# Where two sets of attention masks are made and turned, and which queue fetches the position bias

## The edit

VectorE now makes only the masks of A0 ahead of it, and TensorE turns only those four tiles. The masks of A2 and A4 are made by VectorE inside A0, in the turn of its first batch, between the fourth and fifth maximum of the second batch. TensorE turns these eight tiles at the end of F0, and ScalarE copies them out. BS is read from `relb_line` by a transfer on POOL's queue that casts to bfloat16 on the way; the staging transfer, VectorE's cast and its wait are gone. TensorE waits for that transfer at the start of A2.

```diff
# sync engine
-            line = t["relb_line"]
-            skew = [bass.AP(line.tensor, 512 * a, [[1, P], [1024, H], [1, 384]]) for a in range(2)]
-            sp.dma_start(stage, skew[0]).then_inc(relb_in, 16)
             sp.dma_start(BT, skew[1]).then_inc(bt_in, 16)
# TensorE, ahead of A0
-            for k in range(3):
-                for b in range(B):
-                    n = 4 * k + b
-                    pe.wait_ge(masks_s, ONE + 3 * (b + 1))
...
-            pe.wait_ge(mt_ready, ONE + 12)
+            def turn_masks(n):
+                k, b = n // 4, n % 4
+                pe.wait_ge(masks_s, ONE + (b + 1 if k == 0 else 12))
+                if n >= 2:
+                    pe.wait_ge(mt_ready, ONE + n - 1)
+                else:
+                    pe.wait_ge(relb_sb, ONE + n + 1)
+                for kt in range(TB):
+                    for qt in range(TB):
+                        last = nc.tensor.transpose(Mb[n % 2][:, kt * S + qt * P:kt * S + qt * P + P],
+                                                   MS[:, k, b, qt, kt * P:kt * P + P], identb)
+                last.then_inc(mt_psum, 1)
+
+            for n in range(4):
+                turn_masks(n)
+            pe.wait_ge(mt_ready, ONE + 4)
# TensorE, attention(p)
                 if p == A2:
                     pe.wait_ge(bt_in, 16)
+                    pe.wait_ge(relb_in, 16)
# TensorE, behind experts(p)
+                if p == F0:
+                    for n in range(4, 12):
+                        turn_masks(n)
+                    pe.wait_ge(mt_ready, ONE + 12)
# VectorE, ahead of A0
-                    issue(v.tensor_scalar(MS[:, 1, b, j, :], km_i[:, b, :], -MASKED, MASKED, ALU.mult, ALU.add))
-                    issue(v.tensor_scalar(MS[:, 2, b, j, :], qk_i[:, b, j, :], -MASKED, MASKED, ALU.mult, ALU.add))
                 settle()
-                dve.sem_inc(masks_s, 3)
-            for n in range(12):
+                dve.sem_inc(masks_s, 1)
+            for n in range(4):
...
-            dve.wait_ge(relb_in, 16)
-            v.tensor_copy(BS, stage).then_inc(bs_ready, 1)
-            dve.wait_ge(bs_ready, ONE + 1)
+            dve.wait_ge(relb_out, 16)
+            def later_masks():
+                for b in range(B):
+                    for j in range(TB):
+                        issue(v.tensor_scalar(MS[:, 1, b, j, :], km_i[:, b, :], -MASKED, MASKED, ALU.mult, ALU.add))
+                        issue(v.tensor_scalar(MS[:, 2, b, j, :], qk_i[:, b, j, :], -MASKED, MASKED, ALU.mult, ALU.add))
+                settle()
+                dve.sem_inc(masks_s, 8)
# VectorE, attention(p), batch b
                         maxima(p, b + 1, range(4))
+                    if p == A0 and b == 0:
+                        later_masks()
# ScalarE, behind experts(p)
+                if p == F0:
+                    for n in range(4, 12):
+                        act.wait_ge(mt_psum, ONE + n + 1)
+                        a_(MT[:, n // 4, n % 4, :, :].rearrange("p t q -> p (t q)"), Mb[n % 2][:, 0:2 * S], ACT.Copy).then_inc(mt_ready, 1)
# POOL, at its start
+            pool.wait_ge(relb_out, 16)
+            pool.wait_ge(ctx_ready, ONE + 2)
+            nc.gpsimd.dma_start(BS, skew[0]).then_inc(relb_in, 16)
```

More of the change, by code:

```diff
@@ L469, in program @@
         relb_sb = sem("relb_sb", "dve")
-        bs_ready = sem("bs_ready", "dve")
         ctx_psum = sem("ctx_psum", "pe")
@@ L1254, in exchange @@
                                           bass.IndirectOffsetOnAxis(ap=from_slot[:, k, n:n + 1], axis=0)).then_inc(gathered[2 * k + n // 4], 16)
+        skew = [bass.AP(t["relb_line"].tensor, 512 * a, [[1, P], [1024, H], [1, 384]]) for a in range(2)]
         phases = range(8)
@@ L1841, in _ @@
                                           gt[:, 0, b * TB + j, 0:1], None, ALU.min))
-                    issue(v.tensor_scalar(MS[:, 1, b, j, :], km_i[:, b, :], -MASKED, MASKED, ALU.mult, ALU.add))
-                    issue(v.tensor_scalar(MS[:, 2, b, j, :], qk_i[:, b, j, :], -MASKED, MASKED, ALU.mult, ALU.add))
                 settle()
-                dve.sem_inc(masks_s, 3)
-            for n in range(12):
+                dve.sem_inc(masks_s, 1)
+            for n in range(4):
                 dve.wait_ge(mt_psum, ONE + n + 1)
-                v.tensor_copy(MT[:, n // 4, n % 4, :, :].rearrange("p t q -> p (t q)"), Mb[n % 2][:, 0:2 * S]).then_inc(mt_ready, 1)
-            dve.wait_ge(relb_in, 16)
-            v.tensor_copy(BS, stage).then_inc(bs_ready, 1)
-            dve.wait_ge(bs_ready, ONE + 1)
+                v.tensor_copy(MT[:, 0, n, :, :].rearrange("p t q -> p (t q)"), Mb[n % 2][:, 0:2 * S]).then_inc(mt_ready, 1)
+            dve.wait_ge(relb_out, 16)
[6 more added lines that the diff above has]
+                dve.sem_inc(masks_s, 8)
             def prepare(p, b):
```

## The computation

```python
x = x + tanh(g_xattn[0]) * L0_xattn(layernorm(x), ctx, mask_BxS2)            # A0: MS[0]
x = x + tanh(g_ffn[0])   * L0_ffn(layernorm(x))                              # F0: 8 experts
x = x + tanh(g_xattn[1]) * L1_xattn(layernorm(x), ctx, ctx)                  # A1: no mask
x = x + tanh(g_ffn[1])   * L1_ffn(layernorm(x))                              # F1
x = x + tanh(g_xattn[2]) * L2_xattn(ctx, layernorm(x), mask_Bx1x1xS2, bias)  # A2: MS[1], BS, BT
x = x + tanh(g_ffn[2])   * L2_ffn(layernorm(x))                              # A3 (causal), F2
x = x + tanh(g_xattn[3]) * L3_xattn(layernorm(x), ctx, ctx, mask_BxSxS2)     # A4: MS[2]
x = x + tanh(g_ffn[3])   * L3_ffn(layernorm(x))                              # 6 layers
```

## The kernel as it stood

| what | before |
| --- | --- |
| median of 3 runs | 2371.98 us (2365.57 to 2374.54) |
| profiled execution | 2370.18 us, span 2368.0 us |
| TensorE matmul (PE) busy | 2020.8 us, 85% |
| VectorE (DVE) busy | 1304.9 us, 55% |
| ScalarE (ACT) busy | 967.7 us, 41% |
| GpSimd (POOL) busy | 429.9 us, 18% |
| chain that ended last | PE 59%, DVE 19%, ACT 9%, issue 9% |
| relb_line to SBUF | 2 transfers of 3072 KB, 21.5 us to landing (median) |

### Profiler output for the unedited kernel

How to read it: one execution, slowest core, us unless ns; L and a number is a source line. 1 busy time by engine, 2 the same in 40 slices (tenths; PEclk the granted TensorE clock), 3 DMA queues, 4 the chain that set the end, 5 groups by cost and what they waited for, 6 DMA issues and landing times.

```text
span 2368.0 us, 60969 instructions
## 1 busy us (share of the span) xinstructions
PE 2020.8 (85%) x25792; PEld 1219.2 (51%) x25792; DVE 1304.9 (55%) x3229; ACT 967.7 (41%) x1580; POOL 429.9 (18%) x134
## 2 busy tenths in 40 slices
PE   4987988699899878654986999999999999999996
PEld 2335743345434334351333676666666666666665
DVE  5553144533433355414446766776766777677763
ACT  0332424222122212220333656556656656655653
POOL 0000000000000000022004333333332342342340
PEclk9897987789999978666897999999999999999998
DMA  8000100000000010021010000000000000000000
GB/s 237 1 1 27 38 7 1 19 19 28 10 1 1 1 36 1 1 81 27 18 43 2 2 29 22 3 29 19 5 29 12 13 29 12 13 29 12 12 2 11
DMA packets 45058, 52.21 MB, mean 22 GB/s; under 512 B 5248, under 2 KB 38992, under 8 KB 43776
## 3 DMA queue, kind: packets, MB, share of 16 engines
q1 hardware_dynamic: 43776, 46.32, 6.5%
q0 software_dynamic: 1024, 2.10, 0.3%
HBM read 44.67 MB, written 3.74 MB: 20 GB/s over the span
## 4 chain that ended last, share of the span: by engine, by line
PE 59%; DVE 19%; ACT 9%; issue 9%; POOL 1%; SPq 1%; DMA 0%; POOLq 0%; DVEq 0%; ACTq 0%
PE double L1666 4%; PE mixed L821 4%; PE single L1446 4%; ACT arena L1153 4%; PE double L711 4%; PE single L679 4%; PE double L1487 3%; PE double L728 3%; PE mixed L847 3%; PE mixed L1514 3%; PE single L1442 2%; PE double L1484 2%; DVE arena L962 2%; PE double L1482 2%; DVE arena L958 2%
## 5 line engine op out<-in xcount | busy, mean ns | idle before, releaser
L1235 POOL TENSOR_TENSOR arena<-arena 128x2048 f32<-128x2048 f32 x48 | 217.8, 4538 | 587.8 <-DVE arena L958 587.8
L1889 DVE TENSOR_REDUCE mx<-single 128x2 f32<-128x512 f32 (+1 forms) x320 | 207.9, 664 | 171.1 <-PE single L1446 168.7
L2179 ACT ACTIVATE arena<-double 128x1024 f32<-128x1024 f32 (+1 forms) x160 | 148.6, 983 | 306.4 <-PE double L1495 306.4
L679 PE MATMUL single<-arena 128*128 128x512 f32 x384 | 212.5, 637 | 9.7 <-issue 6.0
L1248 POOL DMA_INDIRECT slots_in<-arena x16 | 15.5, 972 | 1016.1 <-DVEq L2036 1011.6
L1153 ACT ACTIVATE arena<-double 32x1024 f32<-32x1024 f32 x192 | 194.6, 1014 | 4.6 <-PE double L773 0.8
L1239 POOL TENSOR_TENSOR arena<-arena 128x2048 f32<-128x2048 f32 x48 | 172.8, 3621 | 76.1 <-DVEq L969 76.1
L957 DVE TENSOR_TENSOR arena<-single,arena 128x512 f32<-128x512 f32 x192 | 132.1, 688 | 98.4 <-ACT arena L1123 96.4
L1446 PE MATMUL single<-arena 32*128 32x256 bf16 (+1 forms) x640 | 136.2, 300 | 9.5 <-DVE mx L1889 4.5
L958 DVE TENSOR_TENSOR arena<-single,arena 128x512 f32<-128x512 f32 x192 | 130.7, 681 | 0.0
L1123 ACT ACTIVATE arena<-single 128x512 f32<-128x512 f32 x192 | 115.1, 600 | 32.6 <-PE single L679 30.5
(11 more groups left out here) (291 smaller groups left out, 3601.6 us busy)
## 6 DMA issues: line engine op xcount, KB each, us to landing
arena<-in_w SPq DMA_DIRECT2D x32, 256.0 KB, 3.1
arena<-relb_line SPq DMA_DIRECT2D x2, 3072.0 KB, 21.5
arena<-in_l_wqkv SPq DMA_DIRECT2D x6, 1024.0 KB, 5.0
arena<-in_l_wqkv SPq DMA_DIRECT2D x6, 512.0 KB, 3.4
arena<-in_l_wo SPq DMA_DIRECT2D x6, 512.0 KB, 3.9
arena<-in_w SPq DMA_DIRECT2D x16, 176.0 KB
arena<-in_l_w SPq DMA_DIRECT2D x6, 384.0 KB, 2.9
arena<-in_cb SPq DMA_DIRECT2D x1, 2016.0 KB
```

What stands on the lines that cost most here:

```text
L679: mm(bank[k % 2], xsT[:, j * P:j * P + P], wqk[:, 512 * c:512 * c + 512], start=True, stop=True).then_inc(pj_psum, 1)
L1235: gp.tensor_tensor(t1[:, j, :], t1[:, j, :], t2[:, j, :], ALU.add).then_inc(pool_step, 1)
L1889: v.tensor_reduce(mx[:, qt, 2 * hp:2 * hp + 2], bank[i % 2].rearrange("p (h k) -> p h k", h=2)[:, :, seen_keys(p, qt)], AX.X, ALU.max).the ...
```

## On the chip

About level: a run takes 0.43% less time than it did.

| kernel | executions | median us | ratio to the kernel before, 95% interval |
| --- | --- | --- | --- |
| changed, first timing | 15 beside 15 of before | 2357.71 beside 2368.35 | 0.9957 (0.9937 to 0.9978) |
| changed, second timing | 12 beside 23 of before | 2364.75 beside 2367.75 | 0.9982 (0.9960 to 1.0004) |

The first timing is the result of the forecast. The two intervals overlap; the mean of the two ratios is 0.997, which is 7 us of 2368 us. The forecast counted from 2372 us, the median of the first 3 executions of the kernel before; all 15 that stand beside the changed kernel have 2368.35 us.

What follows compares the result with a forecast made beforehand. One chain was taken to set the start of the first attention phase: VectorE makes masks, TensorE turns them, VectorE copies them, then TensorE's filler starts. The sum was 2372 - 8.4 + 2.3 - 1 = 2365 us, range 2356 to 2374 us.

Steps and rivals of the forecast that it cites:

- time won at the start: Start of the first attention phase: a third of mask making and copying stays ahead, so the filler starts about 8.4 us earlier.
- price of the moved masks: Second batch of the first attention phase: 16 masks take VectorE 3.8 us after the fourth maximum; about 2.3 us given back.
- The cast was not on the path: Ahead of the first attention phase: VectorE's dropped cast ran while TensorE was in the filler, so no gain was counted.
- The turns behind the expert phase nearly hidden: Before the second attention phase: eight turns, 4.7 us with VectorE's copies, perhaps 6 with ScalarE's, nearly hidden in 6.28 us idle.
- a microsecond at the next start: Start of the second attention phase: a busier TensorE may start at the higher clock, worth a microsecond.
- The way to slower, a low grant that lasts: Stretch after 97 us: clock grant 0.79 instead of 1.00 adds 17 us, near 2382 us; slower by over 0.5%: 0.06.

## Afterwards

### Why the prediction was right in its sum and not in all its terms

The main cause of the outcome: TensorE's filler and first transposes of the first attention phase wait for 4 masks made, turned and copied instead of 12, and VectorE no longer waits there for a staged copy of the position bias and casts it, because POOL's transfer casts on the way. The first scores came at 44.27 and 43.84 us in two profiles of the changed kernel, at 52.66 us in the second profile of the kernel before and at 51.88 us in its first, 7.6 to 8.8 us earlier; where the causal attention phase begins, behind all that was changed, 5.1 to 6.0 us of lead are left (835.36 us twice, against 840.44 and 841.37 us). The measured 0.9957 is about 10 us with an interval of 5 to 15 us; a second timing gave 0.9982, about 4 us, with an interval from 9 us faster to 1 us slower. The forecast was 7 us, counted from 2372 us; the forecast lies in both intervals, and the lead shown by the traces in the second and at the lower edge of the first. What the median of the first timing has beyond it is not shown to be the change's: it fits the scatter of the granted clock. That the sum came so near is in part luck, as the time won at the start and the price of the moved masks were each forecast 0.6 to 0.7 us too large, and the two errors cancel.

- **Time won at the start, forecast 8.4 us.** A third of the making and copying of masks was to stay ahead of TensorE's filler. Right in kind, a little too large where it was forecast: counted from VectorE's first cast of the loaded constants, the filler starts 7.8 us earlier in both profiles. The copies came out as forecast (2.34 us against 7.11 / 3 = 2.4 us). The making did not shrink to a third: 2.76 us against 1.92 us. A batch of six masks took 1.44 us and, with the masks moved but the staged transfer and cast put back, a batch of two 0.63 us: about 0.2 us for each mask and 0.23 us that stay, as each of the four batches still ends in a wait for its own results. That makes 2.53 us; the other 0.23 us stand only in kernels in which POOL issues its transfer in the same stretch (with that transfer alone, all 24 masks took 6.05 instead of 5.76 us). The first scores came 8.4 us earlier, counted the same way, which is luck: the filler took 0.6 us less up to the first transposes (4.74 and 4.94 us, against 5.37 and 5.59 us), and with the same start but the later masks in VectorE's idle time it took 5.39 us.
- **The cast was not on the path.** VectorE's cast of the position bias, which the change drops, was said to cost nothing, as it ran beside TensorE's filler. True of the kernel before, and only of it: there the cast ended at 47.51 us, 1.85 us before VectorE's next input was ready. With the masks moved and the staged transfer and VectorE's cast put back, VectorE waited 11.05 us for the staged bias, and the first scores came at 50.40 us, 1.5 to 2.3 us earlier than in the kernel before instead of 7.6 to 8.8 us; the causal phase began at 843.54 us, behind the kernel before, and the kernel took 2366.65 us, ratio 0.9995 (0.9976 to 1.0013). With the transfer on POOL's queue alone the ratio was 0.9999 (0.9980 to 1.0018), the first scores came at 52.76 us and the causal phase at 840.80 us. Neither half gains anything measurable by itself. The times alone cannot settle this, as the first of these intervals overlaps that of the changed kernel's second timing; the timelines show that the masks' move needs the transfer to get most of its start. The sum was near because both halves were in it, but the prediction did not see that the one needs the other. The Trainium skill's page "DMA: Bandwidth & Descriptors", section "SWDGE vs HWDGE vs iDMA", says that a transfer that changes the type has to be issued by GpSimd; no run here tried another queue. Here issuing it took POOL 1.41 us, and it landed after 23.1 us, some 570 us ahead of its first use.
- **The moved masks, forecast 2.3 us back.** VectorE now makes the 16 masks of two later phases between the fourth and the fifth row maximum of the second batch of the first attention phase. It is 1.6 us: from the first to the seventh maximum of that batch it took 9.75 us in both profiles of the changed kernel, and 8.15 us in the kernel before and with the masks made in VectorE's idle time behind the first negation. The whole phase agrees: 139.54 us with them in that idle time, 140.91 us between two maxima, at nearly the same granted clock. Two sizes were too large: the masks put off the fifth maximum by 3.4 us and not by 3.8 us, as they are made in one go and not in four batches that each end in a wait, and the seventh began 0.8 us behind the fifth's end and not 1.1 us. TensorE was held up for 1.53 us.
- **The turns behind the expert phase nearly hidden, and a microsecond at the next start.** TensorE turns the eight moved masks behind the first expert phase, where it was idle. At the full clock they took 5.05 us of 6.28 us idle time, and the first products of the second attention phase 0.70 us instead of 1.22 us; its first scores followed the first transposes after 5.64 us instead of 6.86 us, which is 1.2 us. The kernel before with 24 more filler products in that idle time, and no mask turned there, had the same 0.70 us. The Trainium skill's page "TensorE: Matmul & The Clock Gate", Part 1, says that "the default state is throttled, and activity releases the throttle": the trace agrees, with 1.22 us behind 6.28 us of idle time and 0.70 us behind 1.22 us. But in the second profile of the changed kernel the filler behind the turns ran partly at the low clock, took 6.23 us instead of 3.63 us, and the phase began 2.5 us late, of which turns and filler make 1.4 us and the expert phase ahead of them 1.1 us. "Nearly hidden" missed that: turns and filler together fit the idle time only at the full clock.
- **The way to slower, a low grant that lasts.** The 17 us did not come. The grant did differ from execution to execution, and both ways: the causal attention phase, which the change does not touch, took 139.7 us at a grant of 0.85 and 149.5 us at 0.76 in two profiles of the same changed kernel, and the first attention phase of the unedited kernel before 139.5 us and 142.5 us. The spread it brings in one phase, 9.8 us, is larger than any term of the sum. From 100 to 160 us, where the low grant was to last, the grant was 1.00 in all eight profiles; the medians of four sets of executions of the kernel before lie between 2367.75 and 2371.40 us, so the scatter of single executions largely averages out.

### What to carry to other kernels

Work ahead of the first phase that only later phases need can go into a later engine's wait, but ask which wait ends next: here the move of the masks alone brought the first scores 1.5 to 2.3 us forward and no gain in time that could be measured, and 7.6 to 8.8 us once the transfer and cast behind it were moved as well. Where moved work is to go, look for a gap in the receiving engine's own timeline: the same 3.4 us of masks cost 1.6 us between two maxima and nothing in an idle stretch one batch step earlier. When a gain of a few tenths of a per cent is judged from two profiles, compare a mark right behind the changed code (5 to 6 us here) rather than the ends (20 us in the first profile), and in several profiles of each kernel.

### What the runs showed of the hardware that was not expected

The same kernel's granted clock falls differently in each execution, on one core, by enough to hide a change of this size: the 12 executions of the changed kernel in the second timing went from 2355.59 to 2374.66 us. Over the 139 executions that have a mean grant recorded, with one offset for each kernel and set, 0.001 of mean granted clock goes with 1.65 us (a straight-line fit). At one and the same grant, 0.922, the fit puts the changed kernel at 2360.4 us (first timing) and 2363.3 us (second) and the kernel before at 2368.0, 2367.6 and 2367.8 us in its three sets: 4 to 8 us, which holds both the lead of the traces and the forecast of about 7 us. The same fit puts the masks' move alone at 2367.8 us and POOL's transfer alone at 2370.3 us, no better than the kernel before, and the changed kernel with the later masks in VectorE's idle time at 2362.7 us. It puts the kernel before with 24 more filler products at 2370.4 us, so this kernel's lower median (2366.35 beside 2371.40 us) went with its higher grant. This is a correlation: what sets the grant of an execution is not shown, and a change of the work may shift it.
